# Four places for routed rows instead of two, and two expert loads issued after the scatter instead of during it

## What was changed

The results of the routed rows get four places in y_rows, each with a semaphore, in place of two; y_rows and xTp change regions. The row numbers in the sorted array are floats instead of integers. Rows without a token are marked with 2048 and up from one zero row alone, and VectorE turns the numbers into targets, spread over four spare tiles by two small operations (spread_unread), at the opening of the first expert. SyncE issues the loads of the second expert's first two matrices behind the reads of the sorted rows, not ahead of its wait for the scatter. In the chunks, the statistics of block 2, one logits copy, one product of a minGRU unit and one piece of a weight split change places in VectorE's order (the piece on ScalarE too). Of the last four stores ScalarE's queue issues two.

```diff
+    WAYS = 4
-    SPLIT_PIECES = {7: (0,), 8: (1, 2), 9: (3,), 11: (4,), 12: (5,), 13: (6, 7), 14: (8, 9), 18: (10,), 27: (11,),
+    SPLIT_PIECES = {7: (0,), 8: (1, 2), 11: (3, 4), 12: (5,), 13: (6, 7), 14: (8, 9), 18: (10,), 27: (11,),
...
-        y_rows = at("y_rows", [P, 2 * D], F32, r_xl + 2 * K)
+        y_rows = at("y_rows", [P, WAYS * D], F32, r_ring + 24 * K)
-        xTp = at("xTp", [P, 2, KD, P], F32R, r_ring + 24 * K)
+        xTp = at("xTp", [P, 2, KD, P], F32R, r_xl + 2 * K)
...
@@ sync
-            sp.wait_ge(split_lo, 4)
-            sp.dma_start(stage[:, 0, :], ew1[1]).then_inc(early_land[0], 16)
-            sp.wait_ge(split_lo, 5)
-            sp.dma_start(stage[:, 1, :], ew2[1]).then_inc(early_land[1], 16)
             sp.wait_ge(scattered, 16 * TILES)
             sp.wait_ge(routed, 1)
...
             sp.dma_start(row_ids[:].unsqueeze(2), x_sorted[0:XT * P, :].rearrange("(j p) d -> p j d", p=P)[:, :, D:D + 1],
                          allow_slow_non_contiguous=True).then_inc(ids_land, 16)
+
+            sp.wait_ge(split_lo, 4)
+            sp.dma_start(stage[:, 0, :], ew1[1]).then_inc(early_land[0], 16)
+            sp.wait_ge(split_lo, 5)
+            sp.dma_start(stage[:, 1, :], ew2[1]).then_inc(early_land[1], 16)
             sp.wait_ge(split_lo, 6)
             sp.dma_start(stage[:, 2, :], ew3[1]).then_inc(early_land[2], 16)
...
-            for i in range(BT):
+            for i in range(0, BT, 2):
@@ gpsimd
-            pool.sem_inc(y_free, 2)
+            pool.sem_inc(y_free, WAYS)
...
-            pool.wait_ge(ids_land, 16)
+            pool.wait_ge(ids_done, 1)
             for i in range(XT):
                 pool.wait_ge(y_taken, i + 2)
                 to_tokens(i)
-                if i:
-                    pool.wait_ge(y_stored[(i - 1) % 2], 16 * ((i - 1) // 2 + 1))
+                if i >= WAYS - 1:
+                    j = i - (WAYS - 1)
+                    pool.wait_ge(y_stored[j % WAYS], 16 * (j // WAYS + 1))
                     pool.sem_inc(y_free, 1)
@@ scalar
+            for i in range(1, BT, 2):
+                t = (BLOCKS - 1) * BT + i
+                act.wait_ge(summed, BLOCKS + i)
+                act.dma_start(out_v[:, t, :], fetched[:, t, :]).then_inc(out_stored, 16)
@@ vector
+            late_product = {25}
...
+                    if c - 1 in late_product:
+                        unit_product(late_scan[c - 1])
                     unit_scan(late_scan[c - 1])
...
                 for u in UNIT.get(c, ()):
+                    if u == UNITS - KD - 1:
+                        row_stats(2, 2)
+                        row_moments(2, 2)
                     unit_value(u)
+                    if u == UNITS - 1:
+                        copy_logits(LOG_END[c])
+                    if c not in late_product:
+                        unit_product(u)
...
-                if c in LOG_END:
-                    copy_logits(LOG_END[c])
-                if c == 38:
-                    row_stats(2, 2)
-                    row_moments(2, 2)
...
+            def spread_unread():
+                dve.wait_ge(ids_land, 16)
+                dve.scalar_tensor_tensor(out=unread[:], in0=row_ids[:], scalar=float(TILES * P), in1=unread_by[:, 0:XT],
+                                         op0=ALU.is_ge, op1=ALU.mult).then_inc(unread_done, 1)
+                dve.wait_ge(unread_done, 1)
+                dve.tensor_tensor(to_rows[:], row_ids[:], unread[:], ALU.add).then_inc(ids_done, 1)
```

More of the change, by code:

```diff
@@ L85, in build @@
     GRU_PIECE = {4: 0, 5: 1, 6: 2, 7: 3}
-    SPLIT_PIECES = {7: (0,), 8: (1, 2), 9: (3,), 11: (4,), 12: (5,), 13: (6, 7), 14: (8, 9), 18: (10,), 27: (11,),
+    SPLIT_PIECES = {7: (0,), 8: (1, 2), 11: (3, 4), 12: (5,), 13: (6, 7), 14: (8, 9), 18: (10,), 27: (11,),
                     **{44 + n: (12 + n,) for n in range(12)}}
     x_sorted = nc.dram_tensor("x_sorted", [(XT + MORE + 2) * P, D + 1], F32, kind="Internal").ap()
-    y_tokens = nc.dram_tensor("y_tokens", [(TILES + 2) * P, D], F32, kind="Internal").ap()
+    y_tokens = nc.dram_tensor("y_tokens", [(TILES + WAYS) * P, D], F32, kind="Internal").ap()
     with ExitStack() as ctx:
@@ L217, in build @@
         turns = small("turns", [P, TOTAL + 1], U16)
-        r_one = place[0]
-        zero_odd = small("zero_odd", [P, D + 1])
-        x_one = at("x_one", [P, D], F32, r_one)
+        x_one = small("x_one", [P, D])
         singles = small("singles", [P, EXPERTS])
@@ L226, in build @@
         row_ids = small("row_ids", [P, XT])
+        unread = small("unread", [P, XT])
+        unread_by = small("unread_by", [P, 2 * WAYS * WAYS])
+        to_rows = small("to_rows", [P, XT], I32)
         ps = ctx.enter_context(nc.psum_tensor("ps", [P, 8, NB], F32))
@@ L248, in build @@
         q_land = [sem(f"q_land{b}") for b in range(1, BLOCKS)]
-        zeroed = sem("zeroed"); zero_id = sem("zero_id"); zero_set = sem("zero_set"); ids_set = sem("ids_set"); ids_land = sem("ids_land")
+        zeroed = sem("zeroed"); zero_id = sem("zero_id"); zero_set = sem("zero_set"); ids_set = sem("ids_set"); ids_land = sem("ids_land"); unread_done = sem("unread_done"); ids_done = sem("ids_done")
         pool_const = sem("pool_const"); dve_const = sem("dve_const");
@@ L268, in build @@
         gT_ps = sem("gT_ps"); gT_hi = sem("gT_hi"); gT_lo = sem("gT_lo")
-        tile_done = sem("tile_done"); y_taken = sem("y_taken"); y_stored = [sem(f"y_stored{p}") for p in range(2)]; y_free = sem("y_free")
+        tile_done = sem("tile_done"); y_taken = sem("y_taken"); y_stored = [sem(f"y_stored{p}") for p in range(WAYS)]; y_free = sem("y_free")
         fetch_land = [sem(f"fetch_land{b}") for b in range(BLOCKS)]
@@ L349, in _ @@
             sp.dma_start(share_third[:], w3s).then_inc(share_land[2], 16)
-            sp.wait_ge(zero_set, 2)
-            sp.wait_ge(zero_id, 2)
+            sp.wait_ge(zero_set, 1)
+            sp.wait_ge(zero_id, 1)
             for j in range(XT + 2):
                 sp.wait_ge(h_lo, HC + j * 3 // 4)
-                sp.dma_start(x_sorted[j * P:(j + 1) * P, :], (zero_row, zero_odd)[j % 2][:]).then_inc(zeroed, 16)
+                sp.dma_start(x_sorted[j * P:(j + 1) * P, :], zero_row[:]).then_inc(zeroed, 16)
             sp.wait_ge(split_lo, 1)
@@ L389, in _ @@
             sp.wait_ge(split_lo, 3 * SPLITS)
-            sp.wait_ge(y_stored[0], ((back + 1) >> 1) * 16)
-            sp.wait_ge(y_stored[1], (back >> 1) * 16)
+            for p in range(WAYS):
+                sp.wait_ge(y_stored[p], ((back + (WAYS - 1 - p)) >> 2) * 16)
             tokens_v = y_tokens[0:TILES * P, :].rearrange("(t p) d -> p t d", p=P)
@@ L423, in _ @@
             gather(0)
-            pool.iota(zero_row[:, D:D + 1].bitcast(I32), [[0, 1]], base=TILES * P, channel_multiplier=1).then_inc(zero_id, 1)
-            pool.iota(zero_odd[:, D:D + 1].bitcast(I32), [[0, 1]], base=(TILES + 1) * P, channel_multiplier=1).then_inc(zero_id, 1)
+            pool.iota(zero_row[:, D:D + 1], [[0, 1]], base=TILES * P, channel_multiplier=1,
+                      allow_small_or_imprecise_dtypes=True).then_inc(zero_id, 1)
             pool.memset(mhalf[:], -0.5).then_inc(pool_const, 1)
@@ L436, in _ @@
             pool.iota(rank8[:], [[0, TILES], [-1, EXPERTS]], base=EXPERTS, channel_multiplier=0,
+                      allow_small_or_imprecise_dtypes=True).then_inc(pool_const, 1)
+            pool.iota(unread_by[:], [[0, 2 * WAYS], [P, WAYS]], base=0, channel_multiplier=0,
                       allow_small_or_imprecise_dtypes=True).then_inc(pool_const, 1)
@@ L462, in _ @@
             pool.wait_ge(zeroed, 16 * (XT + 2))
-            pool.iota(xn2[:, :, D].bitcast(I32), [[P, TILES]], base=0, channel_multiplier=1).then_inc(ids_set, 1)
+            pool.iota(xn2[:, :, D], [[P, TILES]], base=0, channel_multiplier=1,
+                      allow_small_or_imprecise_dtypes=True).then_inc(ids_set, 1)
             pool.wait_ge(placed, 1)
@@ L476, in to_tokens @@
                 pool.indirect_dma_start(
-                    out=y_tokens, out_offset=bass.IndirectOffsetOnAxis(ap=row_ids[:, i:i + 1].bitcast(I32), axis=0),
-                    in_=y_rows[:, i % 2 * D:(i % 2 + 1) * D], in_offset=None,
-                    bounds_check=(TILES + 2) * P - 1, oob_is_err=True).then_inc(y_stored[i % 2], 16)
-            pool.wait_ge(ids_land, 16)
+                    out=y_tokens, out_offset=bass.IndirectOffsetOnAxis(ap=to_rows[:, i:i + 1], axis=0),
+                    in_=y_rows[:, i % WAYS * D:(i % WAYS + 1) * D], in_offset=None,
+                    bounds_check=(TILES + WAYS) * P - 1, oob_is_err=True).then_inc(y_stored[i % WAYS], 16)
+            pool.wait_ge(ids_done, 1)
             for i in range(XT):
@@ L485, in _ @@
                 to_tokens(i)
-                if i:
-                    pool.wait_ge(y_stored[(i - 1) % 2], 16 * ((i - 1) // 2 + 1))
+                if i >= WAYS - 1:
+                    j = i - (WAYS - 1)
```

(21 more changed lines are left out.)

## What the kernel has to compute

```python
h = tok_mlp(codebook[x])                            # 256 -> 1024 -> 256, gelu
h = h + mingru(layernorm(h))                        # two layers, scan along the sequence
xf = layernorm(h).reshape(-1, 256)                  # 2048 rows
shared = (gelu(xf @ w1s) * (xf @ w2s)) @ w3s        # 256 -> 1024 -> 256
idx = argmax(xf @ Wg, axis=-1)                      # one of 8 experts a row
final = zeros_like(xf)
for e in range(8):
    y = (gelu(xf @ W1[e]) * (xf @ W2[e])) @ W3[e]
    final = final + where((idx == e)[:, None], y, 0.0)
return h + shared + final
```

## Baseline

| | before |
|---|---|
| time, median of 3 runs | 489.27 us (489.18 to 489.71) |
| time of the profiled execution | 489.65 us |
| its span in the trace | 487.9 us |
| TensorE matmul, busy | 477.8 us (98%) |
| VectorE, busy | 330.0 us (68%) |
| ScalarE, busy | 247.0 us (51%) |
| GpSimd, busy | 82.7 us (17%) |
| chain that ended last | PE 81%, DVE 10%, ACT 3%, issue 3% |
| granted TensorE clock | full speed in all 40 slices |

### One profiled run, no edit

The page is one execution under the profiler, slowest core; times in us unless marked ns, Lnnn a source line. Parts: engine busy times, 40 slices in busy tenths (PEclk is TensorE's granted clock), DMA queues, the critical chain, the costliest instruction groups (busy, mean ns, idle before and its releaser), DMA issues.

```text
span 487.9 us, 8515 instructions
## 1 busy us (share of the span) xinstructions
PE 477.8 (98%) x3052; PEld 427.0 (88%) x3053; DVE 330.0 (68%) x540; ACT 247.0 (51%) x376; POOL 82.7 (17%) x92
## 2 busy tenths in 40 slices
PE   8999999999999999999999999999999999999995
PEld 7898888888888887888788999799999998999885
DVE  3559678578686868868645587646785776777463
ACT  3767774575653463443334556336545473555321
POOL 5431031011011001102460002100200021020351
PEclk9999999999999999999999999999999999999999
DMA  5942121001210002200444455505553356250372
GB/s 156 378 129 85 34 75 55 32 23 48 66 62 1 1 0 93 83 0 23 151 145 79 171 171 201 194 24 182 187 196 145 134 199 215 97 194 14 113 270 93
DMA packets 25543, 55.12 MB, mean 113 GB/s; under 512 B 7264, under 2 KB 18784, under 8 KB 21536
## 3 DMA queue, kind: packets, MB, share of 16 engines
q1 hardware_dynamic: 19472, 43.58, 26.5%
q0 software_dynamic: 2976, 8.14, 4.9%
q10 hardware_dynamic: 3056, 2.88, 2.0%
HBM read 42.25 MB, written 12.35 MB: 112 GB/s over the span
## 4 chain that ended last, share of the span: by engine, by line
PE 81%; DVE 10%; ACT 3%; issue 3%; DMA 1%; POOL 1%; another core or an unknown queue 1%; DVEq 0%; POOLq 0%
PE ps L278 22%; PE ps L279 21%; PE ps L280 21%; PE ps L791 6%; PE ps L793 3%; PE ps L821 2%; DVE hT L1213 1%; DVE w_slots L1241 1%; DVE ps L1219 1%; DVE stats L1278 1%; DMA q<-codebook_in,idx_sb 1%; PE ps L605 1%; PE ps L823 1%; PE ps L640 1%; ACT hT L966 1%
## 5 line engine op out<-in xcount | busy, mean ns | idle before, releaser
L278 PE MATMUL ps<-xW,w_slots 128*128 128x256 f32 x256 | 73.6, 287 | 0.1
L280 PE MATMUL ps<-xW,w_slots 128*128 128x256 f32 x256 | 72.4, 283 | 0.0
L279 PE MATMUL ps<-xW,w_slots 128*128 128x256 f32 x256 | 72.4, 283 | 0.0
L1213 DVE TENSOR_TENSOR hT<-ps,hT 128x512 fp32r<-128x512 f32 x64 | 43.9, 686 | 36.6 <-ACT hT L955 17.1
L476 POOL DMA_INDIRECT y_tokens<-y_rows,row_ids x30 | 36.1, 1203 | 188.1 <-DVE y_rows L1595 169.6
L1575 DVE TENSOR_TENSOR w_slots<-stage,w_slots 128x2048 fp32r<-128x2048 f32 x24 | 54.8, 2285 | 3.3 <-ACT w_slots L1103 2.7
L278 PEld LDWEIGHTS ps<-xW,w_slots 128*128 128x128 f32 x256 | 48.7, 190 | 0.9 <-DVE xW L1347 0.3
L279 PEld LDWEIGHTS ps<-xW,w_slots 128*128 128x128 f32 x256 | 48.8, 191 | 0.0
L280 PEld LDWEIGHTS ps<-xW,w_slots 128*128 128x128 f32 x256 | 48.7, 190 | 0.0
L966 ACT ACTIVATE hT<-ps 128x512 fp32r<-128x512 f32 x32 | 19.1, 597 | 54.6 <-DVE ps L1219 53.0
L791 PE MATMUL ps<-w_slots,hW 128*128 128x512 f32 x128 | 46.6, 401 | 0.0
(11 more groups left out here) (208 smaller groups left out, 1277.1 us busy)
## 6 DMA issues: line engine op xcount, KB each, us to landing
stage<-ew_in SPq DMA_DIRECT2D x24, 1024.0 KB, 4.8
x_sorted<-zero_row SPq DMA_DIRECT2D x16, 128.5 KB
x_sorted<-zero_odd SPq DMA_DIRECT2D x16, 128.5 KB
stage<-w1s_in SPq DMA_DIRECT2D x2, 1024.0 KB, 7.8
fetched<-y_tokens SPq DMA_DIRECT2D x4, 512.0 KB, 5.6
x_pair<-x_sorted ACTq DMA_DIRECT2D x7, 256.0 KB, 2.8
out_rows<-fetched SPq DMA_DIRECT2D x3, 512.0 KB, 3.0
first_stage<-tok_w_in SPq DMA_DIRECT2D x1, 1024.0 KB
```

What stands on the lines that cost most here:

```text
L278: pe.matmul(dst, lhs_hi, rhs_hi, start=start, stop=False, skip_group_check=shares_bank)
L279: pe.matmul(dst, lhs_hi, rhs_lo, start=False, stop=False, skip_group_check=shares_bank)
L280: return pe.matmul(dst, lhs_lo, rhs_hi, start=False, stop=stop, skip_group_check=shares_bank)
L1213: dve.tensor_tensor(hT[:, c % RING, 1, :], ps[:, bank, :], f32(hT[:, c % RING, 0, :]), ALU.subtract).then_inc(h_lo, 1)
```

## Measured

New time over old: 0.9916, so faster.

The time fell from 489.43 us (median of 6 runs, 489.18 to 489.71) to 485.24 us (6 runs, 484.94 to 485.82), a ratio of 0.9916 with a 95% interval of 0.9903 to 0.9929. The profiled execution has a span of 483.1 us after 487.9 us.

The account below looks back on a forecast made before the run. TensorE, busy 477.8 of 487.9 us, was taken to bound the kernel. From 489.3 us, minus 1.1 (moved loads), 0.6 (logits wait) and 0.3 (store queues), plus 0.3 (costs), gave 487.6 us, range 486.4 to 489.3 us.

Parts of the forecast that it names:

- largest term: Scatter, near 239.30 us: moving the loads behind it ends ScalarE's 2.87 us stop and TensorE's wait behind it, minus 1.1 us.
- guess of delayed instructions: ScalarE before its gelu at 239.30 us: the load beside the scatter probably delayed its instruction fetch, a 2.87 us stop.
- order in the chunks: VectorE's row statistics, done just before the logits, now come earlier, so TensorE's wait goes: minus 0.6 us.
- wait of 0.6 us for the logits: TensorE's second wait, put down to row statistics that VectorE did just before; expected to go, minus 0.6 us.
- More places mostly help GpSimd, which idles anyway: Places for the routed results: more of them mostly help GpSimd, an idling engine; no gain was entered in the sum.
- two store queues: Tail behind the last product: the last stores leave from two queues, minus 0.3 us.
- costs: First expert: two VectorE operations, about 0.4 us mostly in slack, and moved loads, the first in time by 2 us; plus 0.3 us.
- wait for xTp: A TensorE wait of 0.5 us for xTp, which the prediction expected to stay.
- counter-case: First expert: loads crowded into 262 to 280 us stall an engine TensorE waits for, about 491 us; chance of slower 0.12.

## Afterwards

### Why the prediction was right or wrong

The direction was right and the size wrong: 485.2 us was measured where 487.6 us was forecast, with 486.4 us as the lower bound. Two things make the gain of 4.2 us, both shown by undoing them. The new order of VectorE's work in the chunks gives TensorE 2.1 us, and the end of GpSimd, brought forward by the four places, gives about 2 us: GpSimd ended 1.9 us behind SyncE in the first profile of the kernel before, though level with it in the second, where this part of the gain is 0.

- **The largest term, 1.1 us for the moved loads, did not exist.** The forecast took ScalarE's stop of 2.87 us, and the TensorE wait of 1.1 us behind it, to come from the load that ran beside the scatter, and expected both to go when the load was moved. A second profile of the same kernel, loads still within the scatter, has no such stop. With this move alone the kernel before took 490.16 us, a ratio of 1.0008 (0.998 to 1.0036), and with the loads put back the changed kernel took 484.39 us. The stop belonged to one execution and is in none of the other seven traces. Its cause is open: TensorE had finished the products that ScalarE waited for at 236.7 us, and ScalarE went on at 239.3. The guess of delayed instructions has no support, for the trace has no transfer of instructions between the one at 223.0 us and the one at 246.0 us.
- **The order in the chunks was mis-sized: 0.6 us forecast, 2.1 us measured.** The wait of 0.6 us for the logits was read rightly, and it went. But the forecast priced one row of the list of waits. The same list had 0.2 us for residual rows, 0.3 us for normalised rows and 0.2 us for the logits copy, and the moved pieces stand just ahead of them on VectorE. With the old order put back, the products fell back by 0.52, 0.35, 0.45 and 0.79 us at four places. That is more than the listed waits of about 1.3 us there, so the list undercounts what these places cost. The pieces were put back all together, so what each is worth alone is not shown.
- **"More places mostly help GpSimd, which idles anyway" was the step that failed worst.** GpSimd's idle time is worthless while TensorE works, but the program ends only when GpSimd has ended too, and that takes it a closing step of 5.14 us. With two places it was still scattering tiles that no token uses at 480.0 us, so that step ended at 487.7 us, behind SyncE's at 485.8. With four places the last scatter is at 469.3 us and the step is over at 477.1 us. With two places (and two spare tiles) put back the kernel took 487.3 us. Keeping four and only making GpSimd wait until 479.9 us gave 487.6 us, which shows that the start of that step is what counts.
- **The two store queues were worth 0.3 us in the forecast**, and the traces bear out about 0.4 us: SyncE ended 3.1 us behind the start of the last product before (485.79 less 482.65 us) and 2.7 us behind it after (482.92 less 480.19). It could count only because GpSimd no longer ended last. It was not tried alone.
- **The costs, forecast at 0.3 us, were right in kind.** The two small VectorE operations took 0.18 and 0.19 us, and the first moved load landed at 263.94 us, 4.7 us before ScalarE took it up, where 2 us had been forecast. The wait for xTp stayed at 0.5 us.
- **The counter-case, a stop at the first expert brought on by the crowded loads, has its like in the trace but not its cause.** TensorE stands there, 1.3 us in the profile after. It stands 1.6 us in the second profile of the kernel before, and 1.5 us in the changed kernel with the loads put back. The stop is at TensorE's branch over the single tiles of the first expert. This branch took 3.3 to 4.4 us in the seven traces that have the stop, and the next product started 0.05 us behind its end. In the first profile of the kernel before it took 2.0 us and left no stop. Why it takes so long, and why it varies, is not shown. The Trainium skill says in "Runtime: NRT & Kernel Launch", section "Instruction fetch mechanics", that a taken branch to a place not yet fetched makes the engine wait for a DMA of its instructions. The trace after agrees in place: 8 KB transfers of instructions stand at 269.06 and 269.11 us, within the branch, which ran from 266.46 to 270.00 us; it does not tell for which engine they were. No run here removed the branch, so the fetch is argued and not shown. The sum of the counter-case also has a slip: 487.6, 1.1 and 2.87 us are 491.6 us and not about 491.

The old order cost 3.4 us in the median and not 2.1. In half of its runs the mean clock was lower. In the profiled one TensorE had stood 2.14 us at that branch, 0.8 us more than in the profile after; the clock then read 0.67 over 5 us, that is 1.2 GHz for 3.4 us of them, and the products behind lost 1.5 us more. Why this happens in some executions, and whether the old order has a part in it, stays open.

### What to carry to other kernels

Look at what each engine does behind the last product, also one whose idle time looks free: every engine must end, and GpSimd's closing step took 5.1 us here once its last wait was over, so work of its own that nobody reads can set the end. Price every small wait ahead of which the change moves something, not only the longest. And take a stop that the trace can't explain for an event of one execution until a second profile of the same kernel shows it again.

### What the runs showed of the hardware that was not expected

- GpSimd's closing step took 5.137 us in each of the eight traces, whether it began at 472.0 us or at 482.8 us. No run changed its length, only the time at which it began.
- Scatters of GpSimd that were issued just before or during a 1 MB load moved nothing until it was nearly done. In the first profile of the kernel before the load's packets ran from 234.36 to 238.68 us. The four scatters that GpSimd issued from 233.11 to 237.08 us moved their first packet at 237.88 us, where the one issued at 231.83 us had begun 1.55 us behind its instruction. The changed kernel with its loads put back shows the same: four scatters issued from 231.11 us on began at 235.88 us, with a load from 232.49 to 236.70 us. So does the second profile of the kernel before: four from 232.82 us on began at 237.64 us, with a load from 234.06 to 238.40 us. The Trainium skill says in "DMA: Bandwidth & Descriptors", section "Queues, rings and completion order", that each DMA engine takes turns between its queues packet by packet. By that rule the scatters should have moved in between, and these traces do not show it; what held them is open. With the loads within the scatter the changed kernel was no slower (484.39 us).
- After a stop of TensorE of 1.78 and of 2.14 us the granted clock fell from 2.4 to 1.2 GHz for 3.4 us, and 128x256 products started 0.21 us apart instead of 0.12 us. After a stop of 1.82 us in another execution it did not fall.
